# First edge network: one chain of roots, roots in nine operations, picks earlier on VectorE, and TensorE's loop hint in mid-turn

## The chip, the cores and the metric

One Trainium2 chip, of which the kernel uses one core. The metric is the device time of one execution in microseconds (us). TensorE (PE) multiplies matrices, and its weight loads are kept apart as PEld; VectorE (DVE), ScalarE (ACT) and GpSimd (POOL) work on tiles in on-chip memory; SyncE (SP) issues most DMAs. Each engine runs its own list of instructions in order and waits on semaphores that other engines raise.

## The reference

The program runs four graph networks one after the other on a graph of 12,500 nodes and 412,500 edges, each behind a layer norm and a relu and each added to the node states. The change concerns the third one, and the inverse roots of all layer norms:

```python
def _mlp(x, w0, b0, w1, b1):
    return jax.nn.silu(x @ w0 + b0) @ w1 + b1

def _ln(x, g, b):
    m = jnp.mean(x, axis=-1, keepdims=True)
    v = jnp.var(x, axis=-1, keepdims=True)
    return (x - m) * jax.lax.rsqrt(v + LN_EPS) * g + b
...
n = _ln(_mlp(node_feat, node_enc_w0, ...), node_enc_g, node_enc_beta)
e = _ln(_mlp(edge_feat, edge_enc_w0, ...), edge_enc_g, edge_enc_beta)
for s in range(S):                     # S = 2
    ce = jnp.concatenate([e, n[senders], n[receivers]], axis=-1)
    e = e + _ln(_mlp(ce, edge_blk_w0[s], ...), edge_blk_g[s], edge_blk_beta[s])
    agg = jax.ops.segment_sum(e, receivers, num_segments=num_nodes)
    n = n + _ln(_mlp(jnp.concatenate([n, agg], axis=-1), ...), ...)
```

The width D is 64.

## The kernel before

Node work is done in node passes (five units of nodes side by side), edge work in edge passes over 104 blocks of 3968 edges, each held in 128 lanes by 35 columns. The edges have been sorted by target beforehand, so that gathers and sums become products with 0/1 matrices. `sorted_mlp` is an edge network and runs twice. The first run (`enc`, round 0) does two networks on each block: the encoder of the edge features (stage 0), and the first update (stage 1). Columns are worked on in five groups (`PARTS5`): four of 8 columns and one of 3.

A block passes through three bodies of a software pipeline. In body k the engines work on block k in stage 0 (`new`), on block k-1 in stage 1 (`main`) and on block k-2 in what comes behind (`out_`). For stage 0, TensorE turns the edge features (`attr_`, L2331), multiplies (`hidden0`, L2342; `out0`, L2351); VectorE adds the bias (`leave0`, L2029), ScalarE squares, VectorE sums the squares (`var0`, L2044) and takes the inverse roots (`roots0`, L2110). In the next body VectorE scales with them (`norm0`, L1997), TensorE turns the result (`first_`, L2361), gathers node data into the hidden sums with the picks (`gather`, L2386 and L2393), and multiplies again (`hidden1`, `out1`, L2426); VectorE again adds the bias (`leave1`, L2038), sums squares (`var1`, L2049), takes roots (`roots`, L2100) and, one body later, scales (`norm1`, L2004). TensorE sums by target (`sums`, L2453) and closes a body with `carry` (L2459 and 35 one-column matmuls, L2461).

`picks` (L1989, L1990) makes a group's 0/1 matrices on VectorE from rows that SP loads (`load_rows` loads those of groups 0 and 1 of block k when `picks` of group 1 of block k-1 is done); `windows` (L2055 to L2061) splits a node window into three bf16 parts. Groups 0 and 1 of block k are picked in body k, groups 2 to 4 in body k+1. In VectorE's `body_enc` the order is written out by hand, in steps s = 0 to 7; the lines at the end of a body:

```python
if new and s == NG:                    # NG = 5
    windows(k, x, before)
    picks(k, x, 0, before)
if new and s == NG + 1:
    picks(k, x, 1, before)
...                                    # behind the steps:
roots0(k, before)
var1(k - 1, y, 4)
roots(k, before)
```

The inverse root of a variance is one scaling (`tensor_scalar`) and then `newton`: a bit shift and a subtraction for a first guess, and three rounds of Newton's step with three operations each. Each operation waits for the one before it (`vr` counts them), on a tile `stat` of 70 columns, 35 for stage 0 and 35 for stage 1. `node_newton` is the same for five node units in turn. In stage 1 `ps_o1` is a single bank (`NB` = 1), so `out1` of a group waits until `leave1` of the group before has emptied it.

`in_pairs` writes out the first six bodies and then a loop whose turn holds two of them; `hint_back_edge` puts a prefetch hint for the branch back at the head of each turn. There are 49 turns.

Of the kernel before, what the change touches and what calls it, by code (L numbers as in the profile page):

```python
# [45 lines left out]
RSQRT_STEPS = 12  # L46
# [41 lines left out]
def in_pairs(eng, n, delay, body):  # L88

    assert n % 2 == 0 and n > 6  # L90
    for k in range(6):
        body(k, k % 2, k)
    with eng.bass.Fori(3, n // 2, engines=[eng.engine], hint_back_edge=True) as j:
        body(j * 2, 0, 6)
        body(j * 2 + 1, 1, 6)
    for k in range(n, n + delay):
        body(k, k % 2, 6)
# [13 lines left out]
def _gnn(nc, ctx, ins, out):  # L111
# [436 lines left out]
    def newton(dve, chain, p, i, value, out_, t):  # L548
# [5 lines left out]
        dve.tensor_scalar(t.bitcast(I32), value.bitcast(I32), 1, None, ALU.logical_shift_right).then_inc(chain.sem, 1)  # L554
        dve.wait_ge(chain.sem, chain.at(names[1], i))
        dve.tensor_scalar(out_.bitcast(I32), t.bitcast(I32), -1.0, float(0x5F3759DF), ALU.mult, ALU.add).then_inc(chain.sem, 1)
        for r in range(3):
            dve.wait_ge(chain.sem, chain.at(names[2 + 3 * r], i))
            dve.scalar_tensor_tensor(out=t, in0=out_, scalar=-0.5, in1=value, op0=ALU.mult, op1=ALU.mult).then_inc(chain.sem, 1)
            dve.wait_ge(chain.sem, chain.at(names[3 + 3 * r], i))  # L560
            dve.tensor_tensor(t, t, out_, ALU.mult).then_inc(chain.sem, 1)
            dve.wait_ge(chain.sem, chain.at(names[4 + 3 * r], i))
            dve.scalar_tensor_tensor(out=out_, in0=t, scalar=1.5, in1=out_, op0=ALU.add, op1=ALU.mult).then_inc(chain.sem, 1)
# [1172 lines left out]
    def sorted_mlp(st, name, rnd):  # L1736
# [40 lines left out]
        vr = Chain(shared("mlp_rsqrt_v"), again * 2 * RSQRT_STEPS * (BLOCKS + 1), (rsqrt_names("dev0") if enc else []) + rsqrt_names("dev"))  # L1777
# [75 lines left out]

        UNIT0_ROOT = f"dev0_rsqrt{RSQRT_STEPS - 1}"

# [102 lines left out]
        def vector(dve):  # L1958
# [144 lines left out]
            def roots0(k, before):  # L2103
                if inside(k):
                    dve.wait_ge(v0.sem, v0.end(k))
                if before:
                    dve.wait_ge(vr.sem, vr.at(UNIT0_ROOT, k - 1))
                    dve.wait_ge(vu.sem, vu.end(k - 1))
                v, r, w = (stat[:, n, 0:CELLS] for n in (1, 0, 2))
                dve.tensor_scalar(v, v, 1.0 / D, EPS, ALU.mult, ALU.add).then_inc(vr.sem, 1)  # L2110
                newton(dve, vr, "dev0", k, v, r, w)
# [209 lines left out]
        def tensor(pe):  # L2321
# [172 lines left out]
            in_pairs(pe, BLOCKS, 2, body)  # L2494
# [568 lines left out]
    def node_newton(dve, q, ready, p, i, value, out_, t):  # L3063
# [3 lines left out]
        for u in range(K):  # L3067
            dve.wait_ge(*ready(u, names[1], i))
            dve.tensor_scalar(t(u).bitcast(I32), value(u).bitcast(I32), 1, None, ALU.logical_shift_right).then_inc(q[u].sem, 1)
        for u in range(K):  # L3070
            dve.wait_ge(*ready(u, names[2], i))
            dve.tensor_scalar(out_(u).bitcast(I32), t(u).bitcast(I32), -1.0, float(0x5F3759DF), ALU.mult, ALU.add).then_inc(q[u].sem, 1)
        for r in range(3):
            for u in range(K):
                dve.wait_ge(*ready(u, names[3 + 3 * r], i))
                dve.scalar_tensor_tensor(out=t(u), in0=out_(u), scalar=-0.5, in1=value(u), op0=ALU.mult, op1=ALU.mult).then_inc(q[u].sem, 1)
            for u in range(K):
                dve.wait_ge(*ready(u, names[4 + 3 * r], i))
                dve.tensor_tensor(t(u), t(u), out_(u), ALU.mult).then_inc(q[u].sem, 1)
            for u in range(K):  # L3080
# [501 lines left out]
```

## Time and profile before

| | |
|---|---|
| median of three runs | 18172.39 us (18166.81 to 18178.23) |
| profiled execution | 18176.88 us |
| its span | 18175.2 us |
| busy: PE, PEld | 14091.7 us (78%), 12229.2 us (67%) |
| busy: DVE, ACT, POOL | 13399.8 us (74%), 7133.0 us (39%), 4607.0 us (25%) |
| granted TensorE clock, mean | 0.814 of full speed |

The span is the time from the first to the last instruction of one profiled execution. The shares of the span are means over stages with different limits, so the stage that the change touches is read by itself: the first edge network runs from about 7290 to 12530 us. The clock is a share of 2.4 GHz, and 0.5 stands for 1.2 GHz. Idle time of an engine is listed with what released it; "issue" is idle time for which the profile shows no wait. Starts of instructions on VectorE can lie a little ahead of the end of the one before.

### The profile page before, as it was taken

To read this page: it belongs to the slowest core of one execution; us is meant where nothing else is said; L and a number is where in the kernel's file an instruction comes from. 1 tells how busy PE (TensorE), PEld (TensorE's weight loads), DVE (VectorE), ACT (ScalarE), POOL (GpSimd) and SP (SyncE) were. 2 spreads that over 40 slices of the span, in tenths; PEclk is the share of its full clock that TensorE was granted. 3 is DMA by queue.
4 is the path that set the end of the run, shared out by engine and by line. 5 is a ranking of instruction groups with operands and counts; after the bars stand their busy time and mean duration, and the time that the engine had idled before them with its cause. 6 is when DMAs were issued, how large, how long until landed. Compare 5 with 4: busy or idle time off the path is not lost. (4 is left out here: it accounts for less than half of the span.)

```text
span 18175.2 us, 508933 instructions
## 1 busy us (share of the span) xinstructions
PE 14091.7 (78%) x180600; PEld 12229.2 (67%) x180600; DVE 13399.8 (74%) x32882; ACT 7133.0 (39%) x15316; POOL 4607.0 (25%) x4403
## 2 busy tenths in 40 slices
PE   1676677677667995899999999997699999946565
PEld 0566666666656994777777777776577777736565
DVE  2888888888857995656666666665677777769899
ACT  0444445444432332344444444443344444411111
POOL 0677777777741110011111111110000000001111
PEclk9666666666657996999999999998899999967676
DMA  1122222222213551444444444443344444427566
GB/s 58 53 59 59 58 57 59 59 59 58 59 48 112 156 157 56 107 110 110 110 110 110 110 110 111 110 110 83 108 151 151 151 152 152 144 70 210 169 210 178
DMA packets 1347425, 1956.50 MB, mean 108 GB/s; under 512 B 705453, under 2 KB 923252, under 8 KB 1306316
## 3 DMA queue, kind: packets, MB, share of 16 engines
q1 hardware_dynamic: 1046674, 1621.50, 28.8%
q0 software_dynamic: 209664, 186.01, 7.2%
q10 hardware_dynamic: 90300, 137.10, 2.0%
q8 instruction: 666, 10.91, 0.2%
q14 instruction: 121, 0.99, 0.0%
HBM read 1443.57 MB, written 501.97 MB: 107 GB/s over the span
## 5 line engine op out<-in xcount | busy, mean ns | idle before, releaser
L809 POOL DMA_INDIRECT records<-e_sort_rec,e_sort_index x3224 | 3293.2, 1021 | 1351.1 <-issue 921.2
L2393 PEld LDWEIGHTS e_s_ps_h<-e_s_pick,e_s_parts 128*64 128x64 bf16 x61776 | 2044.1, 116 | 215.7 <-issue 67.6
L2393 PE MATMUL e_s_ps_h<-e_s_pick,e_s_parts 128*64 128x128 bf16 x61776 | 2095.7, 227 | 13.7 <-issue 13.6
L1146 PE MATMUL e_sort_acc<-e_sort_thirds,e_sort_hot 128*128 128x48 f32 x6864 | 1488.7, 414 | 301.0 <-DVE e_sort_hot L973 301.0
L1146 PEld LDWEIGHTS e_sort_acc<-e_sort_thirds,e_sort_hot 128*128 128x128 f32 x6864 | 1472.0, 332 | 331.6 <-DVE e_sort_hot L973 331.6
L2512 POOL DMA_DIRECT2D states<-e_s_second_t x520 | 457.8, 880 | 4603.1 <-ACT e_s_second_t L2241 4531.4
L2029 DVE TENSOR_TENSOR e_s_unit<-e_s_ps_o,lane_out 128x512 f32<-128x512 f32 (+1 forms) x520 | 324.0, 623 | 1720.8 <-PE e_s_ps_o L2351 1720.8
L1989 DVE TENSOR_SCALAR e_s_pick<-e_s_rows,lane_below 128x1024 bf16<-128x1024 bf16 (+1 forms) x3120 | 1178.9, 434 | 232.3 <-PE e_s_ps_h L2393 208.3
L2426 PE MATMUL e_s_ps_o<-w_eblk,e_s_act 128*128 128x128 f32 x7488 | 1018.8, 277 | 210.6 <-DVE e_s_unit L2038 210.6
L2503 POOL DMA_INDIRECT e_s_spill<-send,e_s_lists x208 | 218.5, 1050 | 3677.0 <-PE e_s_ps_h L2415 2757.2
L2426 PEld LDWEIGHTS e_s_ps_o<-w_eblk,e_s_act 128*128 128x128 f32 x7488 | 952.3, 192 | 276.9 <-DVE e_s_unit L2038 230.4
L1063 ACT ACTIVATE e_sort_away<-iota,e_sort_slots 128x128 f32<-128x128 f32 x3640 | 1107.5, 388 | 10.1
L1125 PE MATMUL e_sort_y<-e_sort_window,e_sort_turned 128*128 128x128 f32 x6448 | 997.9, 325 | 11.6 <-DVE e_sort_prod L937 7.5
L1125 PEld LDWEIGHTS e_sort_y<-e_sort_window,e_sort_turned 128*128 128x128 f32 x6448 | 952.3, 234 | 44.6 <-DVE e_sort_prod L937 21.6
L2386 PE MATMUL e_s_ps_h<-e_s_to_hot,e_s_window 128*64 128x512 bf16 (+2 forms) x6240 | 866.9, 383 | 110.0 <-DVE e_s_to_hot L1990 96.1
L2214 ACT ACTIVATE e_s_act<-e_s_ps_h,col_eenc 128x512 f32<-128x512 f32 (+1 forms) x520 | 335.3, 645 | 1533.6 <-PE e_s_ps_h L2342 1533.6
L2453 PE MATMUL e_s_ps_sum<-e_s_unit,e_s_wide 128*128 128x128 f32 x7280 | 899.3, 275 | 0.1
L1111 PE MATMUL e_sort_turn<-ident,e_sort_hot_d 128*128 128x128 bf16 x3224 | 491.6, 306 | 506.0 <-ACT e_sort_turned L1032 498.8
L1400 PE MATMUL e_s_g<-e_s_parts,e_s_pick 128*128 128x48 bf16 x20592 | 768.3, 205 | 120.9 <-DVE e_s_pick_own L1296 64.7
L2453 PEld LDWEIGHTS e_s_ps_sum<-e_s_unit,e_s_wide 128*128 128x128 f32 x7280 | 855.1, 192 | 0.7 <-issue 0.7
L2248 ACT ACTIVATE e_s_act<-e_s_ps_h,col_state 128x512 f32<-128x512 f32 (+1 forms) x1040 | 663.4, 638 | 462.3 <-PE e_s_ps_h L2412 257.5
L1691 PE MATMUL e_s_psp<-e_s_wide,e_s_product 128*128 128x128 f32 x7280 | 839.3, 276 | 3.6 <-DVE e_s_product L1591 3.1
(546 smaller groups left out, 31707.8 us busy)
## 6 DMA issues: line engine op xcount, KB each, us to landing
e_s_rows<-rows_d SPq DMA_DIRECT2D x312, 1088.0 KB, 5.3
e_s_hot<-hots_d SPq DMA_DIRECT2D x520, 560.0 KB, 3.7
e_s_to_rows<-rows_d SPq DMA_DIRECT2D x208, 608.0 KB, 5.7
e_s_rows<-rows_d SPq DMA_DIRECT2D x208, 544.0 KB, 4.3
e_s_rows<-rows_d SPq DMA_DIRECT2D x208, 512.0 KB, 5.2
e_s_to_rows<-rows_d SPq DMA_DIRECT2D x208, 512.0 KB, 6.0
states<-e_s_first_t ACTq DMA_DIRECT2D x416, 256.0 KB, 2.1
states<-e_s_second_t POOLq DMA_DIRECT2D x416, 256.0 KB, 4.0
```

What stands on the lines that cost most here:

```text
L809: pool.indirect_dma_start(records, bass.IndirectOffsetOnAxis(ap=index[x][:, t:t + 1], axis=0), rec[x][:, t, :], None,).then_inc(written[x] ...
L1063: last = act.activation(away[:, n - c, :], iota128[:, :], ACT.Square, scale=-1.0, bias=slots[x][:, n, 1:2])
L1125: mm = pe.matmul(ps_y[j % 2][0:LANES, (n - t) * AF:(n - t + 1) * AF], turned[x][:, n, :], window[x][:, :], start=True, stop=True)
L1146: mm = pe.matmul(acc[sum_bank(c)][:, sum_at(c)], hot[:, c, :], thirds[:, c, :, :].rearrange("p h f -> p (h f)"), start=False, stop=last an ...
L1400: mm = pe.matmul(ps_g[g][:, at:at + 3 * F], pick[x][:, h, c * LANES:(c + 1) * LANES], parts[:, SPAN * c + h, :, :].rearrange("p r f -> p ( ...
L1691: mm = pe.matmul(ps_spread[:, 0:LANES], product[x][:, c].rearrange("p a f -> p (a f)"), wide[:, c * LANES:(c + 1) * LANES], start=c == 0, ...
L1989: dve.tensor_scalar(pick[p][:, h, 0:(f - c) * LANES], rows_[:, c * LANES:f * LANES], lane_below[:, h:h + 1], None, ALU.is_equal).then_inc( ...
L2248: act.activation(act1[p][:, 0:turned(s)], hidden_bank(x, s)[:, 0:turned(s)], ACT.Silu, bias=(col_state if enc else col_state1)[:, :]).then ...
L2386: pe.matmul(halves[half][:, 0:n_ * LANES], window[:, r, 1, :], to_pairs[:, half, 0:n_, :], start=r == 0, stop=False, skip_group_check=True)
L2393: mm = pe.matmul(halves[half][:, j * LANES:(j + 1) * LANES], parts[:, SPAN * c + h, r, :], pick[p][:, h, (c - c0) * LANES:(c - c0 + 1) * L ...
L2426: mm = pe.matmul(ps_o1[p % NB][:, j * LANES:(j + 1) * LANES], act1[p][:, j * LANES:(j + 1) * LANES], W[f"eblk1{rnd}"][:, :], start=enc, st ...
L2453: mm = pe.matmul(ps_sum[:, 0:2 * D if enc else D], wide[s][:, (c - c0) * LANES:(c - c0 + 1) * LANES], units_of(x, c), start=c == 0, stop=F ...
```

## The change

Three things change.

The inverse root is written in eight operations behind the scaling instead of eleven (`RSQRT_STEPS` 12 to 9): the first guess is one operation, then one step of a higher order and one Newton step. That holds for `newton` and for `node_newton`, so for both edge networks and all node passes.

In the first edge network `roots0` and `roots` become `both_roots`, one chain on all 70 columns at the body's end, behind the last sum of squares; `norm0` and `norm1` wait for its end. And `windows` and the `picks` of groups 0 and 1 move up to the end of step 4.

TensorE's loop there has its hint between the two bodies of a turn instead of at its head.

```diff
-def in_pairs(eng, n, delay, body):
+def in_pairs(eng, n, delay, body, hint_between=False):
...
+            j = nc.snap(turn, min_val=3, max_val=n // 2 - 1)
+            body(j * 2, 0, 6)
+            hint = eng.mark_branch_hint_location()
+            body(j * 2 + 1, 1, 6)
+            nc.regs_alu(turn, turn, 1, op=ALU.add)
+            eng.br_lt(turn, n // 2, on_true=f"{name}_turn", on_false=f"{name}_end").branch_hint(hint)
...
     def newton(dve, chain, p, i, value, out_, t):
...
-        dve.tensor_scalar(t.bitcast(I32), value.bitcast(I32), 1, None, ALU.logical_shift_right).then_inc(chain.sem, 1)
+        dve.tensor_scalar(out_.bitcast(I32), value.bitcast(I32), -0.5, float(0x5F3759DF), ALU.mult, ALU.add).then_inc(chain.sem, 1)
         dve.wait_ge(chain.sem, chain.at(names[1], i))
-        dve.tensor_scalar(out_.bitcast(I32), t.bitcast(I32), -1.0, float(0x5F3759DF), ALU.mult, ALU.add).then_inc(chain.sem, 1)
-        for r in range(3):
...
+        dve.tensor_tensor(t, out_, value, ALU.mult).then_inc(chain.sem, 1)
...
+        dve.scalar_tensor_tensor(out=t, in0=t, scalar=-10.0 / 3, in1=t, op0=ALU.add, op1=ALU.mult).then_inc(chain.sem, 1)
...
             def norm0(k, x, s):
...
-                    dve.wait_ge(vr.sem, vr.at(UNIT0_ROOT, k))
+                    dve.wait_ge(vr.sem, vr.end(k))
...
-            def roots0(k, before):
+            def both_roots(k, before):
                 if inside(k):
                     dve.wait_ge(v0.sem, v0.end(k))
+                if mains(k, before):
+                    dve.wait_ge(v1.sem, v1.end(k - 1))
                 if before:
-                    dve.wait_ge(vr.sem, vr.at(UNIT0_ROOT, k - 1))
+                    dve.wait_ge(vr.sem, vr.end(k - 1))
                     dve.wait_ge(vu.sem, vu.end(k - 1))
-                v, r, w = (stat[:, n, 0:CELLS] for n in (1, 0, 2))
+                if outs(k, before):
+                    dve.wait_ge(vw.sem, vw.end(k - 2))
+                v, r, w = (stat[:, n, :] for n in (1, 0, 2))
...
-                    if new and s == NG:
+                    if new and s == NG - 1:
                         windows(k, x, before)
                         picks(k, x, 0, before)
-                    if new and s == NG + 1:
                         picks(k, x, 1, before)
-                if new or main:
-                    roots0(k, before)
                 if main:
                     var1(k - 1, y, 4)
                 if new or main:
-                    roots(k, before)
+                    both_roots(k, before)
...
-            in_pairs(pe, BLOCKS, 2, body)
+            in_pairs(pe, BLOCKS, 2, body, hint_between=enc)
```

What stands where, on VectorE in a turn's first body, before: the picks of group 0, then `leave0` of group 4 (128x192) and `leave1` of group 3, then the picks of group 1 and `leave1` of group 4. ISA and REGISTER_ALU rows are register work for the waits.

```order
L1983 ISA
L1989 TENSOR_SCALAR e_s_pick<-e_s_rows,lane_below 128x1024 x3
L1990 TENSOR_SCALAR e_s_to_hot<-e_s_to_rows,lane 128x1024
L2025 REGISTER_ALU
L2027 REGISTER_ALU
L2029 TENSOR_TENSOR e_s_unit<-e_s_ps_o,lane_out 128x192
L2038 TENSOR_TENSOR e_s_unit<-e_s_ps_o,lane_out 128x512
L2044 TENSOR_REDUCE e_s_stat<-e_s_sq 128x8
L2049 TENSOR_REDUCE e_s_stat<-e_s_sq 128x8
L1989 TENSOR_SCALAR e_s_pick<-e_s_rows,lane_below 128x1024 x3
L1990 TENSOR_SCALAR e_s_to_hot<-e_s_to_rows,lane 128x1024
L2038 TENSOR_TENSOR e_s_unit<-e_s_ps_o,lane_out 128x192
```

The same place now (line numbers of the changed kernel: L2006 and L2007 are the picks, L2046 `leave0`, L2055 `leave1`):

```order
L2006 TENSOR_SCALAR e_s_pick<-e_s_rows,lane_below 128x1024 x3
L2007 TENSOR_SCALAR e_s_to_hot<-e_s_to_rows,lane 128x1024
L2042 REGISTER_ALU
L2044 REGISTER_ALU
L2046 TENSOR_TENSOR e_s_unit<-e_s_ps_o,lane_out 128x512
L2055 TENSOR_TENSOR e_s_unit<-e_s_ps_o,lane_out 128x512
L2061 TENSOR_REDUCE e_s_stat<-e_s_sq 128x8
L2066 TENSOR_REDUCE e_s_stat<-e_s_sq 128x8
L2042 REGISTER_ALU
L2044 REGISTER_ALU
L2046 TENSOR_TENSOR e_s_unit<-e_s_ps_o,lane_out 128x192
L2055 TENSOR_TENSOR e_s_unit<-e_s_ps_o,lane_out 128x512
```

The picks of group 1 (and, ahead of them, those of group 0 and the windows) now stand ahead of `leave0` of group 3, and nothing stands between the last four bias additions but sums.

On VectorE at the body's end, before: the end of the first chain, the last sum of squares and the start of the second chain.

```order
L562 REGISTER_ALU
L563 SCALAR_TENSOR_TENSOR e_s_stat<-e_s_stat 128x35
L2049 TENSOR_REDUCE e_s_stat<-e_s_sq 128x3
L2094 ISA
L2100 TENSOR_SCALAR e_s_stat<-e_s_stat 128x35
L553 REGISTER_ALU
L554 TENSOR_SCALAR e_s_stat<-e_s_stat 128x35
```

The same place now, the last sums of squares (L2061, L2066) and the start of the one chain:

```order
L2061 TENSOR_REDUCE e_s_stat<-e_s_sq 128x3
L2066 TENSOR_REDUCE e_s_stat<-e_s_sq 128x8
L2066 TENSOR_REDUCE e_s_stat<-e_s_sq 128x3
L2122 ISA
L2124 ISA
L2131 TENSOR_SCALAR e_s_stat<-e_s_stat 128x70
L567 ISA
L568 TENSOR_SCALAR e_s_stat<-e_s_stat 128x70
```

The two chains of 35 columns have become one of 70 behind all sums.

On TensorE at the head of a turn, before (L93 is the loop):

```order
L2461 MATMUL e_s_ps_sum<-ones_lane,e_s_hot 128x1 x35
L93 UNCONDITIONAL_BRANCH
L93 BRANCH_PREFETCH_HINT
L93 ISA
L2328 ISA
L2331 MATMUL e_s_ps_h<-ident,e_s_lists 128x128 x2
```

And now in the middle of a turn, between the `carry` of the first body (L2477, L2479) and `attr_` of the second (L2349):

```order
L2477 MATMUL e_s_ps_sum<-e_s_merged,e_s_shift 128x64
L2479 MATMUL e_s_ps_sum<-ones_lane,e_s_hot 128x1 x35
L101 BRANCH_PREFETCH_HINT
L2349 MATMUL e_s_ps_h<-ident,e_s_lists 128x128 x2
L2349 MATMUL e_s_ps_h<-ident,e_s_lists 24x128
```

The hint has moved by one body, half a turn; TensorE's matmuls keep their order.

## Rows read from the trace of the kernel before

**Rows 1.** Busy time by stretch: from:to, length, each engine's busy, clock, DMA.
```profile
7290.00:12530.00 5240.00, 4743.04 (x61724) 4100.59 (x61725) 3164.89 (x8715) 2283.41 (x3927) 559.74 (x615) 0.94 0.44 109
```

**Rows 2.** Waits of PE, 7290 to 12530: total us, times, longest.
```profile
PE e_s_ps_u L2361 <- DVE e_s_unit L1997: 250.8, 104, 4.9
PE e_s_ps_o L2426 <- DVE e_s_unit L2038: 209.8, 103, 2.8
...
PE e_s_ps_h L2331 <- issue: 13.8, 48, 0.4
PE e_s_ps_h L2393 <- issue: 13.6, 15, 1.2
```

**Rows 3.** Timeline of PE, 9019 to 9037: start, us, instruction, [idle before].
```profile
9019.11 1.06 PE L2351 MATMUL e_s_ps_o<-w_eenc,e_s_act 128*128 128x128 f32 x8
...
9023.43 1.06 PE L2426 MATMUL e_s_ps_o<-w_eblk,e_s_act 128*128 128x128 f32 x8
9026.52 0.71 PE L2426 MATMUL e_s_ps_o<-w_eblk,e_s_act 128*128 128x128 f32 x4 [2.03 <-DVE e_s_unit L2038]
...
9032.80 1.16 PE L2342 MATMUL e_s_ps_h<-e_s_attr_t,w_pairs 128*128 128x128 f32 x8
9036.65 0.66 PE L2361 MATMUL e_s_ps_u<-ident,e_s_unit 128*128 128x128 f32 x4 [2.68 <-DVE e_s_unit L1997]
```

**Rows 4.** Timeline of DVE over the same end of a block.
```profile
9020.36 0.69 DVE L2029 TENSOR_TENSOR e_s_unit<-e_s_ps_o,lane_out 128x512 f32<-128x512 f32 x1 [4.47 <-PE e_s_ps_o L2351]
...
9022.89 0.22 DVE L2055 CAST e_s_window<-e_s_window_in 128x128 bf16<-128x128 f32 x1
...
9025.52 0.35 DVE L2029 TENSOR_TENSOR e_s_unit<-e_s_ps_o,lane_out 128x192 f32<-128x192 f32 x1
9025.79 0.68 DVE L2038 TENSOR_TENSOR e_s_unit<-e_s_ps_o,lane_out 128x512 f32<-128x512 f32 x1
...
9027.57 1.27 DVE L1989 TENSOR_SCALAR e_s_pick<-e_s_rows,lane_below 128x1024 bf16<-128x1024 bf16 x3
...
9029.15 0.35 DVE L2038 TENSOR_TENSOR e_s_unit<-e_s_ps_o,lane_out 128x192 f32<-128x192 f32 x1
...
9030.27 0.17 DVE L2110 TENSOR_SCALAR e_s_stat<-e_s_stat 128x35 f32<-128x35 f32 x1
...
9032.86 0.34 DVE L2049 TENSOR_REDUCE e_s_stat<-e_s_sq 128x3 f32<-128x192 f32 x1
...
9035.90 0.69 DVE L1997 TENSOR_TENSOR e_s_unit<-e_s_unit,e_s_stat 128x512 f32<-128x512 f32 x1
...
9037.81 0.22 DVE L2084 TENSOR_TENSOR e_s_rest<-e_s_rest,e_s_scaled 128x64 f32<-128x64 f32 x1
```

**Rows 5.** Two short stretches (columns of rows 1), and one gather at either clock.
```profile
9028.00:9031.00 3.00, 3.00 (x36) 1.83 (x35) 2.90 (x11) 0.88 (x4) 0.00 (x0) 0.50 0.54 126
9038.10:9041.40 3.30, 3.30 (x68) 3.30 (x64) 3.30 (x8) 0.01 (x1) 0.00 (x0) 0.50 0.00 0
9037.90 3.80 PE L2393 MATMUL e_s_ps_h<-e_s_pick,e_s_parts 128*64 128x128 bf16 x72
9047.81 2.18 PE L2393 MATMUL e_s_ps_h<-e_s_pick,e_s_parts 128*64 128x128 bf16 x72
```

**Rows 6.** Timeline of PE at the head of another turn, 8470 to 8475.
```profile
8470.09 0.54 PE L2331 MATMUL e_s_ps_h<-ident,e_s_lists 128*128 128x128 f32 x3 [0.26 <-issue]
...
8473.31 1.58 PE L2393 MATMUL e_s_ps_h<-e_s_pick,e_s_parts 128*64 128x128 bf16 x49 [1.24 <-issue]
```

**Rows 7.** DVE in a node pass (timeline), and one group of the whole span.
```profile
308.61 0.44 DVE L3076 SCALAR_TENSOR_TENSOR n_v<-n_v 125x4 f32<-125x4 f32 x5
308.97 0.44 DVE L3079 TENSOR_TENSOR n_v<-n_v 125x4 f32<-125x4 f32 x5
L3069 DVE TENSOR_SCALAR n_v<-n_v 125x4 int32<-125x4 int32 x175 | 15.5, 158 | 0.0
```

**Rows 8.** A wait of PE in the second edge network, 12990 to 15920.
```profile
PE e_s_ps_h L2386 <- DVE e_s_to_hot L1990: 16.1, 35, 0.6
```

More of the change, by code:

```diff
@@ L45 @@
 EPS = 1e-5
-RSQRT_STEPS = 12
+RSQRT_STEPS = 9
 class Chain:
@@ L92, in in_pairs @@
         body(k, k % 2, k)
-    with eng.bass.Fori(3, n // 2, engines=[eng.engine], hint_back_edge=True) as j:
-        body(j * 2, 0, 6)
-        body(j * 2 + 1, 1, 6)
+    if hint_between:
+        nc, name = eng.bass, f"pairs_{eng.bass.next_id()}"
+        turn = nc.alloc_registers(f"{name}_j", engines=[eng.engine])
+        nc.regs_mov(turn, 3)
+        nc.br(f"{name}_turn", engines=[eng.engine])
+        with nc.body(f"{name}_turn", valid_engines=[eng.engine]):
+            j = nc.snap(turn, min_val=3, max_val=n // 2 - 1)
[4 more added lines that the diff above has]
+            eng.br_lt(turn, n // 2, on_true=f"{name}_turn", on_false=f"{name}_end").branch_hint(hint)
+        nc.switch_bb(f"{name}_end")
+    else:
+        with eng.bass.Fori(3, n // 2, engines=[eng.engine], hint_back_edge=True) as j:
+            body(j * 2, 0, 6)
+            body(j * 2 + 1, 1, 6)
     for k in range(n, n + delay):
@@ L1776, in sorted_mlp @@
         v1 = Chain(shared("mlp_var1_v"), again * len(LEFT) * BLOCKS, LEFT if enc else [f"var{g}" for g in G_ALL])
-        vr = Chain(shared("mlp_rsqrt_v"), again * 2 * RSQRT_STEPS * (BLOCKS + 1), (rsqrt_names("dev0") if enc else []) + rsqrt_names("dev"))
+        vr = Chain(shared("mlp_rsqrt_v"), again * RSQRT_STEPS * (BLOCKS + 1), rsqrt_names("dev"))
         vx = chain(shared("mlp_window_v"), ["part0", "less0", "part1", "part2"])
@@ L3068, in node_newton @@
             dve.wait_ge(*ready(u, names[1], i))
[L3069 removed]
+            dve.tensor_scalar(out_(u).bitcast(I32), value(u).bitcast(I32), -0.5, float(0x5F3759DF), ALU.mult, ALU.add).then_inc(q[u].sem, 1)
         for u in range(K):
             dve.wait_ge(*ready(u, names[2], i))
[L3072 removed]
@@ L3073, in node_newton @@
[L3073 to L3080, printed above, removed]
-                dve.wait_ge(q[u].sem, q[u].at(names[4 + 3 * r], i))
-                dve.scalar_tensor_tensor(out=out_(u), in0=t(u), scalar=1.5, in1=out_(u), op0=ALU.add, op1=ALU.mult).then_inc(q[u].sem, 1)
+            dve.tensor_tensor(t(u), out_(u), value(u), ALU.mult).then_inc(q[u].sem, 1)
@@ new lines, in node_newton @@
+        for u in range(K):
+            dve.wait_ge(*ready(u, names[3], i))
+            dve.tensor_tensor(t(u), t(u), out_(u), ALU.mult).then_inc(q[u].sem, 1)
+        for u in range(K):
+            dve.wait_ge(*ready(u, names[4], i))
+            dve.scalar_tensor_tensor(out=t(u), in0=t(u), scalar=-10.0 / 3, in1=t(u), op0=ALU.add, op1=ALU.mult).then_inc(q[u].sem, 1)
+        for u in range(K):
+            dve.wait_ge(*ready(u, names[5], i))
+            dve.scalar_tensor_tensor(out=out_(u), in0=t(u), scalar=5.0, in1=out_(u), op0=ALU.add, op1=ALU.mult).then_inc(q[u].sem, 1)
@@ new lines, in node_newton @@
+        for u in range(K):
+            dve.wait_ge(*ready(u, names[6], i))
+            dve.scalar_tensor_tensor(out=t(u), in0=out_(u), scalar=-0.5 * 0.375 ** 3, in1=value(u), op0=ALU.mult, op1=ALU.mult).then_inc(q[u].sem, 1)
+        for u in range(K):
+            dve.wait_ge(*ready(u, names[7], i))
+            dve.tensor_tensor(t(u), t(u), out_(u), ALU.mult).then_inc(q[u].sem, 1)
+        for u in range(K):
+            dve.wait_ge(*ready(u, names[8], i))
+            dve.scalar_tensor_tensor(out=out_(u), in0=t(u), scalar=1.5 * 0.375, in1=out_(u), op0=ALU.add, op1=ALU.mult).then_inc(q[u].sem, 1)
```

20 lines of the change are left out of this document (12 added, 8 removed).

## The prediction, made before the run

> **What bounds the kernel now.** The stage to read is the first edge network, from 7290 to 12530 us of the span. Its row in the table by stretches [rows 1] shows TensorE busy for 4743 of 5240 us at a mean granted clock of 0.94, VectorE for 3165 and ScalarE for 2283. So TensorE sets the pace, and two things hold it up: idle time, and time at the lower of its two clock levels. The list of who waited for whom [rows 2] names the idle time: 250.8 us before the first transposes of a block (L2361, `first_`) for VectorE's scaling L1997 (`norm0`), 209.8 us before the output matmuls L2426 (`out1`) for VectorE's L2038 (`leave1`), and some 14 us twice for "issue". There are 104 blocks of 50 us, and each wait comes once in a block.
>
> TensorE's timeline over one block's end [rows 3] shows where both lie. `out1` of group 3 ends at 9023.43 + 1.06 = 9024.49; `out1` of group 4, which uses the same bank, starts at 9026.52 after 2.03 us idle. The next block's first gather and hidden products end at 32.80 + 1.16 = 9033.96, and `first_` starts at 9036.65 after 2.68 us idle. VectorE's timeline of the same stretch [rows 4] shows why. It waits 4.47 us up to 9020.36, and then everything comes at once: windows and the picks of group 0 (9022.89 to 9025.52) stand ahead of `leave0` of group 4 and `leave1` of group 3 (9025.79), the picks of group 1 (9027.57 to 9029.15) ahead of `leave1` of group 4. Then two chains of twelve dependent operations run one after the other, from 9030.27 to 9032.86 and, behind a reduction, up to 9035.90. Only then can L1997 run. The first chain belongs to the scaling that TensorE waits for; the second does not, but stands ahead of it in the order.
>
> **What the change does, part by part.** *Windows and picks moved.* They take 9025.52 - 9022.89 = 2.63 and 9029.15 - 9027.57 = 1.58, together 4.21 us, and now stand ahead of `leave0` of group 3, in the 4.47 us for which VectorE waits anyway [rows 4]. So they cost nothing as long as that gap is there; the cover is thin (0.26 us), but what is queued behind, `leave0` of 3 and `leave1` of 2, is asked for by TensorE more than a microsecond later (`out0` of 4 and `out1` of 3 start behind 9022), so that a small overrun is hidden too. The picks' data are loaded (`load_rows`) when those of the block before have been used, some 40 us ahead of the new place; that wait moves by only 5 us of 50.
>
> What it buys: `leave1` of 3 runs as soon as its matmuls end. From `out0` of 3 ending (9019.11 + 1.06 = 9020.17) to VectorE's start (9020.36) is 0.19 us [rows 3, 4], the operation takes 0.68 and TensorE starts 0.05 behind it. So 0.92 us of the 2.03 stay, since both groups share a bank, and 1.11 go: 103 times, **114 us**.
>
> *One chain of roots in nine operations.* From L2110 at 9030.27 to L1997 at 9035.90 are 5.63 us. Now stands there: the reduction (0.34) and nine operations on 70 columns. An operation on 35 takes 2.59/12 = 0.216 from start to start (9030.27 to 9032.86), and the first of them lasts 0.17 where one on 64 columns (L2084) lasts 0.22 [rows 4]: 0.05 more for 29 columns, so for 35 more I take 0.26, and 2.34 for nine, 2.7 in all. With `leave1` of 4 earlier by 1.11 and without the 1.58 of picks ahead of it, L1997 starts 5.6 us earlier, about 9030.3, and is done at 9031.0. TensorE arrives, with its first wait shorter by 1.11, at 9032.9, or about a microsecond earlier if the gather ahead of it runs at the high clock. So the wait before `first_` falls away, with one to two microseconds of cover: **250 us**. What is late next there is TensorE itself.
>
> *The clock.* In the stage it is 0.94, so some 12% of 5240, about 600 us, runs at 1.2 GHz and the rest at 2.4. Two such stretches are in [rows 5], one just behind each of the two idle times. The 72 matmuls for a group's picks last 2.18 us at the high level and 3.80 at 9037.90, behind the second wait. At most half of the slow time, 300 us, can come back. The second wait goes, and with it its stretch: 3.80 - 2.18 = 1.62, and if every other block has it, as one of the two block starts that I read, 84 us; I take 60. The first wait is halved, but the 35 one-column matmuls at the block's end (L2461) stay: between 0 and 200 us, of which I take 60, near the lower end, because an idle microsecond is left there. **120 us**, bounds 0 and 300.
>
> *TensorE's hint.* In turns whose start ran at the high clock, the gather behind the back edge stops once at its 23rd matmul, 1.24 us "issue" in [rows 6]; 15 such stops make the 13.6 us of [rows 2]. In slow turns the code arrived in time. A faster turn meets that stop in each of 49 turns: 49 x 1.2 - 14 = **-45 us**, if the hint's place doesn't change it; +14 if it cures it. No row shows a hint in the middle. I take the -45. Taking the hint off the head can save at most the 0.28 us idle of each back edge (13.8 us in 48); I take 0.
>
> *Other places.* The same nine operations stand in the node passes, five units side by side. A row of five takes 308.97 - 308.61 = 0.36 us [rows 7], 175/5 = 35 chains lose three rows each, and nothing runs beside them: the passes are one chain through VectorE, TensorE and ScalarE. **38 us.** In the second edge network the chain is 35 columns as before and loses three operations, 0.65 us per block; of TensorE's waits only the 16.1 us for L1990 [rows 8] stand behind it. Between 0 and 16, since TensorE's next wait can take it over: **8 us**.
>
> Sum: 114 + 250 + 120 - 45 + 38 + 8 = 485. The profiled execution took 18176.9 us (span 18175.2), 4.5 above the median of the three runs. 18176.9 - 485 = 17691.9, less 4.5: **17688 us**.
>
> **Rivals.** *The clock stays as slow as it is.* For it: the one-column matmuls and an idle microsecond remain, and a slow stretch stands behind the first wait, which only shrinks. Against it: part of the slow stretches plainly follows the wait that goes. Without the 120: 17808 us.
>
> *The hint cures the stop and the clock comes back.* Then -45 becomes +14 and 120 becomes 210, since no stop at the turn's start pulls the clock down: 17688 - 59 - 90 = 17539 us. For it: one stop per turn always at the same matmul looks like code that arrives late. Against it: the stop lies behind the head, not at it.
>
> *The back edge loses its code.* Before, it costs TensorE 0.28 us, so the head of the loop is there when the branch is taken. If a hint given half a turn ahead leaves it unfetched, the turn starts 3.2 us late: from the back edge at 8470.09 to the arrival of the next code at 8473.31 is the one such time in the trace [rows 6]. With a slow stretch behind it (3.80 against 2.18 for one gather [rows 5], and half as much again in what stands around it: 2.5) a miss costs 5.7 us a turn, 279 us in 49 turns. One miss instead of the late stop: 17688 - 45 + 279 = 17922 us. The Trainium skill, "Runtime: NRT & Kernel Launch", section "Instruction fetch mechanics", says that a taken branch to code outside the part held on chip waits for a fetch; by that rule alone every back edge would already pay. The trace of before doesn't agree: 0.28 us per edge, and a stop only 2 us behind it. No run here yet shows it for a hint in another place.
>
> *Slower than before.* The same mechanism, more than once in a turn: the hint in the middle fetches the head in place of the code that comes next, and TensorE misses at the mark, at the back edge and at the code behind the head. At 279 us for each miss per turn, against the gain without the late stop of 530, it decides from 1.9 misses on; two give 18201 us (29 above before), three 18480. For it: the loop's code is streamed, as the late stop shows. Against it: the back edges of before are clean.
>
> *The moved picks don't fit.* If VectorE's gap shrinks with the faster block, `leave1` of 3 is late again and the 114 us are lost: 17802 us, on the side of the first rival.
>
> **How the numbers follow.** Forecast (17610 to 17770) 0.55; clock as slow, or picks that don't fit, 0.19; hint cures and clock comes back 0.14; one miss per turn 0.08; two misses or more 0.04. The range 17560 to 17850 holds the forecast, the first rival and a third of the second. About 0.2% is what a measurement of this kernel can tell from no change, 36 us: faster 0.95, same 0.02 (two misses), slower 0.03 (three).
>
> **What would show it.** In the profile after: VectorE's 4.47 us gap ahead of L2029 is filled with windows and picks; the wait before the second `out1` is near 0.9 us; the wait list no longer has the one before `first_`, or has it with tens of us; the stage's clock is above 0.94 and its length about 4800 us; the node passes are shorter by 38 us in all. "Issue" before the gather's matmuls tells of the hint: near 60 us if the stop stays, near 0 if cured, above 150 at a miss. The prediction is wrong if TensorE's wait for VectorE's scaling stays, if a new "issue" wait appears at the head or the mark, or if slow stretches grow.

## The result, and the profile after

The changed kernel takes 17701.64 us (median of four runs, 17695.5 to 17705.92), the kernel before beside it 18171.61: a ratio of 0.974, 95% interval 0.9725 to 0.9754. The forecast was 17688 us. The span of the profiled execution went from 18175.2 to 17699.5 us, 475.7 less.

The first edge network by itself, in the table by stretches (from:to, length, busy time of PE, PEld, DVE, ACT and POOL with the number of instructions, granted clock, DMA share, GB/s), from TensorE's first to its last matmul there. First the kernel before:

```profile
7293.90:12563.40 5269.50, 4769.03 (x61982) 4124.42 (x61983) 3174.75 (x8755) 2298.78 (x3952) 564.75 (x621) 0.94 0.44 109
```

and the changed kernel:

```profile
7263.70:12130.90 4867.20, 4621.00 (x61982) 4030.58 (x61983) 2938.89 (x7180) 2284.25 (x3952) 587.53 (x622) 0.97 0.48 118
```

The stage is 402.3 us shorter. TensorE runs the same 61982 matmuls, so its 148.0 us less of busy time are the clock's: 0.94 became 0.97. The other 254.3 us are idle time: 5269.5 - 4769.0 = 500.5 before, 4867.2 - 4621.0 = 246.2 now. The list of TensorE's waits in the stage (us in total, times, longest) says which, against [rows 2]:

```profile
PE e_s_ps_h L2411 <- issue: 107.0, 48, 3.5
PE e_s_ps_o L2444 <- DVE e_s_unit L2055: 80.0, 102, 0.9
PE e_s_ps_h L2349 <- issue: 42.0, 48, 1.2
PE e_s_ps_u L2379 <- DVE e_s_unit L2014: 0.8, 1, 0.8
```

The wait before the first transposes (`first_`, L2379, was L2361) has gone, and the one before the output matmuls (L2444, was L2426) fell from 209.8 to 80.0. But the two entries marked "issue" grew: before the gather's matmuls (L2411, was L2393) from 13.6 us in 15 turns to 107.0 in 48, behind the back edge (L2349, was L2331) from 13.8 to 42.0. They took back 122 of the 380 us.

VectorE at a block's end (timeline: start, us, instruction, [idle before]), which answers to [rows 4]:

```profile
9024.02 1.27 DVE L2006 TENSOR_SCALAR e_s_pick<-e_s_rows,lane_below 128x1024 bf16<-128x1024 bf16 x3
...
9027.53 0.69 DVE L2046 TENSOR_TENSOR e_s_unit<-e_s_ps_o,lane_out 128x512 f32<-128x512 f32 x1 [0.26 <-PE e_s_ps_o L2369]
...
9031.70 0.69 DVE L2055 TENSOR_TENSOR e_s_unit<-e_s_ps_o,lane_out 128x512 f32<-128x512 f32 x1 [0.38 <-PE e_s_ps_o L2444]
...
9034.99 0.20 DVE L2131 TENSOR_SCALAR e_s_stat<-e_s_stat 128x70 f32<-128x70 f32 x1
...
9037.33 0.69 DVE L2014 TENSOR_TENSOR e_s_unit<-e_s_unit,e_s_stat 128x512 f32<-128x512 f32 x1
```

The picks fill the gap in which VectorE waited 4.47 us, and 0.26 us of it are left. `leave1` of group 3 waits for its matmuls now, not they for it. The one chain runs from 9034.99 to 9037.33, 2.34 us, and the scaling follows at once.

TensorE's timeline behind a back edge, which answers to [rows 6]:

```profile
9080.47 0.54 PE L2349 MATMUL e_s_ps_h<-ident,e_s_lists 128*128 128x128 f32 x3 [0.71 <-issue]
9080.94 0.84 PE L2404 MATMUL e_s_ps_h<-e_s_to_hot,e_s_window 128*64 128x512 bf16 x6
9081.61 0.83 PE L2411 MATMUL e_s_ps_h<-e_s_pick,e_s_parts 128*64 128x128 bf16 x23
9084.89 1.91 PE L2411 MATMUL e_s_ps_h<-e_s_pick,e_s_parts 128*64 128x128 bf16 x49 [2.44 <-issue]
9086.73 2.08 PE L2360 MATMUL e_s_ps_h<-e_s_attr_t,w_pairs 128*128 128x128 f32 x8
9088.60 0.97 PE L2379 MATMUL e_s_ps_u<-ident,e_s_unit 128*128 128x128 f32 x4
```

It is the stop of before, at the same matmul, but 2.44 us long instead of 1.24, and nearly every turn has it. Behind it L2360 takes 2.08 us where it took 1.16 [rows 3]: the granted clock is 0.50 from 9086.8 to 9088.6 us, the lower level, and 1.00 just ahead of the stop.

### The profile page after: what moved, and what is told of

Its sections match the earlier page's. It is cut to its first block and busy times, and to the rows that moved or that the text cites. A ratio compares the mean times of both kernels' runs of the same rounds, so it can differ in the third digit from the quotient of the medians.

```text
span 17699.5 us, 504368 instructions
## 1 busy us (share of the span) xinstructions
PE 13912.2 (79%) x180289; PEld 12124.8 (69%) x180600; DVE 13068.0 (74%) x30392; ACT 7125.3 (40%) x15316; POOL 4621.6 (26%) x4403
## 3 DMA queue, kind: packets, MB, share of 16 engines
q8 instruction: 666, 10.91, 0.3%
## 5 line engine op out<-in xcount | busy, mean ns | idle before, releaser
L2411 PEld LDWEIGHTS e_s_ps_h<-e_s_pick,e_s_parts 128*64 128x64 bf16 x61776 | 1965.7, 113 | 298.7 <-issue 137.0
L2411 PE MATMUL e_s_ps_h<-e_s_pick,e_s_parts 128*64 128x128 bf16 x61776 | 2028.9, 223 | 108.7 <-issue 108.7
L2006 DVE TENSOR_SCALAR e_s_pick<-e_s_rows,lane_below 128x1024 bf16<-128x1024 bf16 (+1 forms) x3120 | 1179.1, 434 | 372.2 <-PE e_s_ps_h L2411 350.7
L2046 DVE TENSOR_TENSOR e_s_unit<-e_s_ps_o,lane_out 128x512 f32<-128x512 f32 (+1 forms) x520 | 324.9, 625 | 1421.0 <-PE e_s_ps_o L2369 1420.7
L2444 PE MATMUL e_s_ps_o<-w_eblk,e_s_act 128*128 128x128 f32 x7488 | 1015.1, 276 | 98.2 <-DVE e_s_unit L2055 81.6
L2444 PEld LDWEIGHTS e_s_ps_o<-w_eblk,e_s_act 128*128 128x128 f32 x7488 | 949.6, 191 | 147.9 <-DVE e_s_unit L2055 101.4
L2404 PE MATMUL e_s_ps_h<-e_s_to_hot,e_s_window 128*64 128x512 bf16 (+2 forms) x6240 | 824.0, 367 | 90.9 <-DVE e_s_to_hot L2007 78.2
L1419 PEld LDWEIGHTS e_s_g<-e_s_parts,e_s_pick 128*128 128x128 bf16 x20592 | 750.5, 112 | 138.1 <-issue 70.2
```

The lines of the kernel that those rows point to most:

```text
L1419: mm = pe.matmul(ps_g[g][:, at:at + 3 * F], pick[x][:, h, c * LANES:(c + 1) * LANES], parts[:, SPAN * c + h, :, :].rearrange("p r f -> p ( ...
L2006: dve.tensor_scalar(pick[p][:, h, 0:(f - c) * LANES], rows_[:, c * LANES:f * LANES], lane_below[:, h:h + 1], None, ALU.is_equal).then_inc( ...
L2404: pe.matmul(halves[half][:, 0:n_ * LANES], window[:, r, 1, :], to_pairs[:, half, 0:n_, :], start=r == 0, stop=False, skip_group_check=True)
L2411: mm = pe.matmul(halves[half][:, j * LANES:(j + 1) * LANES], parts[:, SPAN * c + h, r, :], pick[p][:, h, (c - c0) * LANES:(c - c0 + 1) * L ...
L2444: mm = pe.matmul(ps_o1[p % NB][:, j * LANES:(j + 1) * LANES], act1[p][:, j * LANES:(j + 1) * LANES], W[f"eblk1{rnd}"][:, :], start=enc, st ...
```

## The experiments

Three questions: what each part is worth alone, why the two waits for "issue" grew, and whether the hint has to do with it. Medians of each kernel and of the kernel before beside it on the same chip. "Loop at slot n" says where TensorE's loop starts in its code, counted from the start of a piece of 256 instructions.

| kernel | us | kernel before | ratio, 95% interval |
|---|---|---|---|
| the change | 17701.64 | 18171.61 | 0.974 (0.9725 to 0.9754) |
| before, nine operations | 17930.88 | 18184.02 | 0.986 (0.9843 to 0.9876) |
| before, one chain | 17917.47 | 18184.02 | 0.9853 (0.9837 to 0.987) |
| before, picks earlier | 17960.46 | 18184.02 | 0.9873 (0.9857 to 0.989) |
| before, hint in mid-turn | 18198.48 | 18184.02 | 1.0008 (0.9999 to 1.0018) |
| before, loop at slot 0 | 18186.31 | 18177.1 | 1.0004 (0.9994 to 1.0014) |
| changed, hint at the head | 17671.97 | 18179.66 | 0.9721 (0.9705 to 0.9737) |
| changed, no hint | 17838.52 | 18179.66 | 0.9814 (0.9798 to 0.983) |
| changed, loop at slot 0 | 17468.6 | 18179.66 | 0.961 (0.9594 to 0.9626) |
| the same, hint at the head | 17469.08 | 18179.66 | 0.961 (0.9594 to 0.9626) |
| changed, loop at slot 100 | 17680.68 | 18177.1 | 0.9723 (0.9707 to 0.9739) |
| slot 0, two products exchanged | 17422.62 | 18177.1 | 0.9583 (0.9567 to 0.9599) |

### The hint's place

The changed kernel with the hint back at the head:

```diff
-            in_pairs(pe, BLOCKS, 2, body, hint_between=enc)
+            in_pairs(pe, BLOCKS, 2, body)
```

> The changed kernel with one part undone: TensorE's hint stands at the head of the turn again, as in the kernel before. Theory A (where the loop's code lies decides when it arrives, not the hint's place): the wait at the back edge stays near 0.9 us and the stop at the gather's 23rd matmul near 2.3 us a turn, and the time stays at 17702, within 20 us. Theory B (the hint in mid-turn is too early, or its fetch is lost, and that is why both waits grew against the kernel before): the back edge falls back to 0.28 us and the stop to 1.2 us, together 1.6 us in 48 turns = 79 us, with up to 60 us of clock behind it: 17570 to 17625.

17671.97 us. Its waits in the stage:

```profile
PE e_s_ps_h L2411 <- issue: 89.9, 53, 4.1
PE e_s_ps_h L2349 <- issue: 42.3, 48, 1.3
```

The back edge waits as long with the hint at the head (42.3) as in mid-turn (42.0), so theory B, which wanted 14 there and a stop of half the size, falls. The 30 us less are more than theory A's 20; 17 of them are the smaller stops. The intervals of the two ratios overlap, so that part isn't settled. (In 6 of these 48 turns the head's code was fetched 6 us ahead of the branch and the head was on time, against one turn with the hint in mid-turn; whether the hint's place does that isn't shown.) The reverse, the kernel before with the hint in mid-turn alone:

> The kernel before with one part of the change alone: TensorE's hint in the middle of the turn. Theory A (the hint's place moves nothing; what moves the code's arrival is how long TensorE works on the last piece of code): back edge near 0.28 us and about 14 stops of 1 us as before, 18172 within 20 us. Theory B (mid-turn is the worse place): back edge 0.9 us and a stop near 2.2 us in every turn: 48 x 2.5 = 120 us more less what the wait for VectorE's scaling right behind takes over (that wait is 1.6 us at the median there): 18200 to 18290.

18198.48 us beside 18184.02, which is close to theory B's 18200, so the waits have to decide: those for "issue" are 10.3 us in 9 turns and 7.1 us at back edges, no more than before. Theory A. Both pairs lean to the same side, mid-turn being 14 and 30 us slower, neither clear of noise. And no hint at all:

```diff
-            hint = eng.mark_branch_hint_location()
...
-            eng.br_lt(turn, n // 2, on_true=f"{name}_turn", on_false=f"{name}_end").branch_hint(hint)
+            eng.br_lt(turn, n // 2, on_true=f"{name}_turn", on_false=f"{name}_end")
```

> The changed kernel without any hint in TensorE's loop of the first edge network. Theory A (with the hint the head is fetched when the turn's last piece of code is entered; without it the code behind the loop is fetched there): each back edge waits for a whole fetch, about 2.5 to 3.2 us instead of 0.9, and the stop behind it stays: 48 x 2 = 96 us and some clock, 17790 to 17900. Theory B (the hint in mid-turn does nothing by the end of the turn): the same time as the changed kernel, 17702 within 20 us.

17838.52 us, 137 more than the changed kernel, within theory A's range. The back edge now waits 3.6 us:

```profile
PE e_s_ps_h L2348 <- issue: 172.5, 48, 4.7
PE e_s_ps_h L2410 <- issue: 57.8, 44, 3.5
```

The stop, which theory A let stay, fell from 107.0 to 57.8 us: behind so late a head the first 23 matmuls of the gather run at the lower clock (0.50 in one such place, 9043.3 to 9046.8 us), the stop begins 3.6 us behind the head's first matmul where the changed kernel has 2.0 (medians), and the code has more time. So the hint matters, but where in the turn it stands does not, as far as these runs can tell. The count of code fetches on the page (queue, packets, MB, share of the DMA engines) says what the hint does. First the changed kernel, then the one without a hint:

```profile
q8 instruction: 666, 10.91, 0.3%
```
```profile
q8 instruction: 713, 11.68, 0.3%
```

10.91 MB in 666 packets are 16.4 KB each, and 47 pieces more are fetched in 48 back edges: without the hint each turn fetches a piece for nothing, by all appearance the one that stands behind the loop. The Trainium skill, "Runtime: NRT & Kernel Launch", section "Instruction fetch mechanics", says that code comes in blocks of 16 KiB (256 instructions), fetched in sequence, and that a taken branch out of the part on chip waits for a fetch. The first agrees with the 16.4 KB, the second with the 3.6 us of this run.

### Where the loop lies in the code

If a turn's last piece is short, little time is left to fetch the head, and if the head's piece is short, little to fetch what follows. So the changed kernel with its loop put at the first of a piece's 256 places:

```diff
+        eng.addr_align(256, offset=0, max_nops=0)
         nc.br(f"{name}_turn", engines=[eng.engine])
```

> The changed kernel, hint in mid-turn, with TensorE's loop shifted in its code by padding ahead of it, so that the loop's first instruction stands at the start of a 16 KiB piece of code and the turn's last piece is longer. Theory A (the code of the head and of what follows it is asked for when the pieces ahead of them are entered, so short pieces leave too little time): the stop at the 23rd matmul (107 us in 48 turns) goes, the back edge falls to about 0.3 us (42 us to 14), and some 70 us of slow clock behind them come back: 17702 - 107 - 28 - 70 = about 17500, range 17440 to 17570. Theory B (the hint's place makes the waits): the back edge's 42 us stay and a stop of the same length stands somewhere behind the head: 17690 to 17710.

17468.6 us, 233 less than the changed kernel, where theory A said 17500. Its stretch, its waits and its code fetches:

```profile
7265.10:11903.60 4638.50, 4533.60 (x61984) 3960.92 (x61984) 2930.36 (x7180) 2282.72 (x3952) 586.44 (x621) 0.99 0.51 124
```
```profile
PE e_s_ps_o L2445 <- DVE e_s_unit L2056: 81.5, 104, 0.9
PE e_s_ps_h L2350 <- issue: 8.2, 48, 0.2
...
PE e_s_ps_h L2412 <- issue: 1.7, 1, 1.7
```
```profile
q8 instruction: 618, 10.13, 0.2%
```

The stop went from 107.0 to 1.7 us and the back edge from 42.0 to 8.2: 139 us. The same matmuls take 87 us less, at a clock of 0.99: a stop had cost its own length and some 60% more behind it. 48 pieces fewer are fetched, one for each back edge: the same turn now lies in one piece less, so the queue is TensorE's. The same with the hint at the head:

> As the kernel with the shifted loop, and the hint at the head of the turn. Theory A: the same time as with the hint in mid-turn, within 20 us, near 17500. Theory B (the hint in mid-turn costs by itself): 30 us or more below the shifted loop with the hint in mid-turn.

17469.08 us, the same. Theory A for both. A third place, with 100 places ahead of the loop in its piece:

```diff
-        eng.addr_align(256, offset=0, max_nops=0)
+        eng.addr_align(256, offset=100, max_nops=0)
```

> The changed kernel with TensorE's loop shifted to another place: its first instruction is the 101st of a 16 KiB piece of 256. Theory A (late code): 156 instructions of the head's piece are left, 84 more than in the changed kernel, whose stop is behind 22 matmuls of the gather; with two instructions for a matmul and its weight load the stop moves to about the 65th matmul (60th to 70th). The turn's last piece is short (about 50 instructions by my count of the turn), so the back edge waits some 2 us, and the stop is about 1.2 us: 48 x 3.2 = 154 us and 40 to 80 of clock on top of the loop at the piece's start (17469): 17660 to 17710. Theory B (the padding or something else than the place helped): 17469 within 20 us, or a stop still at the 23rd matmul.

17680.68 us, within theory A's range. Waits, and one of its stops:

```profile
PE e_s_ps_h L2350 <- issue: 116.0, 48, 2.9
...
PE e_s_ps_h L2412 <- issue: 17.0, 25, 1.6
```
```profile
8895.09 0.36 PE L2412 MATMUL e_s_ps_h<-e_s_pick,e_s_parts 128*64 128x128 bf16 x6 [1.19 <-issue]
```

Six of the gather's 72 matmuls stand behind the stop, so it comes behind the 66th; the theory had the 65th, and 24 of the 25 stops are there (the other is at the loop's end). The back edge waits 2.4 us, since the turn's last piece is now the shortest of the three. So the two waits are code that arrives late.

The trace also holds the start and end of every fetch (queue q8), and these show it directly. In every kernel here with such stops, TensorE goes on 1.4 us behind the end of a fetch (medians 1.40 to 1.44), and a head that is late starts 1.7 to 1.8 us behind the end of its own fetch. The head's fetch starts 6.4 us ahead of the branch back with the loop at slot 0, 1.5 us ahead in the changed kernel, 0.2 us ahead at slot 100, and 1.2 us behind the branch without a hint; with the hint at the head of the turn it is 6.5 us at slot 0 and 1.7 us without the shift. The fetch of the piece behind the head starts 1.1 to 1.2 us behind the branch where the head is on time. That agrees with a piece being asked for when TensorE enters the one ahead of it, though the request itself isn't recorded. Where the head is late, that next fetch starts 2.3 us behind the head's first matmul in the changed kernel (median), where the kernel before has 0.4; with the hint at the head of the turn it is 0.4 us in the 6 turns with the head on time and 2.2 in the other 42. So a late head goes with a still later piece behind it. Why it does isn't shown.

Then the same shift in the kernel before:

> The kernel before with one thing more: TensorE's loop of the first edge network at the start of a 16 KiB piece of code. Theory A (before the change the code was late in a few turns only, and where it wasn't, a wait for VectorE stood behind it anyway): the 13.6 us of stops and up to 9 us at back edges go, part of it into the wait before the first transposes: 18150 to 18184. Theory B (late code cost as much before as after): 233 us less, 17950.

18186.31 us beside 18177.1: no difference beyond noise, as theory A has it (its range ended at 18184). Its stops are gone too (0.8 us of them are left), and the wait for VectorE's scaling, 250.8 us in [rows 2], is 257.8 instead. Late code was nearly free before and costs 233 us after the change.

### The parts alone

The kernel before with the roots in nine operations, in two chains as before (the hunks on `RSQRT_STEPS`, `newton` and `node_newton`):

> The kernel before with the roots in nine operations alone (two chains of 35 columns stay, picks and hint too). Theory A (the wait before the first transposes is one wait that each part shortens until it is gone): 40 chains in the node passes x 1.08 us = 43, second edge network 18, and VectorE's scaling 6 x 0.216 = 1.3 us earlier in a block: 104 x 1.3 = 135 of the 250.8 us, with some 30 us of clock: 18176 - 226 = 17950, range 17900 to 17990. Theory B (the nine operations bring only what the prediction booked for them, 38 + 8, since the second chain stands ahead of the scaling either way): 18110 to 18140.

17930.88 us, 253 less; theory A. Then the one chain on 70 columns, in twelve operations (the hunks on `both_roots`, `norm0`, `vr` and the order at the body's end):

> The kernel before with one chain of roots on 70 columns alone, in twelve operations. Theory A: the stretch from the last sum to the scaling is 0.34 + 12 x 0.24 = 3.2 us instead of 5.6, 2.4 us earlier, as much as the mean of the wait before the first transposes (2.41 us), which goes to a few tenths where it was longest: 200 to 250 us and 30 to 80 of clock: 17850 to 17950. Theory B (the one chain must wait for the last sum of squares, which the first chain didn't; the gain is only one chain's start-up): 18050 to 18150.

17917.47 us, 267 less; theory A. Then windows and picks moved, alone:

> The kernel before with windows and the picks of groups 0 and 1 earlier alone. Theory A: the wait before the second output matmuls goes from 2.03 to 0.78 us (-130 us), and VectorE reaches the scaling 2.7 us earlier while TensorE reaches the transposes 1.25 us earlier, so that wait shrinks by 1.4 us (-150), with 30 to 60 us of clock: 17830 to 17900. Theory B (TensorE's gain at the first wait is handed on to the second, which stands behind twelve plus twelve operations): only the 1.58 us of the second picks are won, 18000 to 18050.

17960.46 us, 224 less: between the theories, 60 us short of A. Waits of TensorE in the stage, with nine operations:

```profile
PE e_s_ps_o L2431 <- DVE e_s_unit L2043: 210.8, 104, 2.8
PE e_s_ps_u L2366 <- DVE e_s_unit L2002: 101.6, 73, 3.3
PE e_s_ps_h L2336 <- issue: 13.3, 48, 0.4
PE e_s_ps_h L2398 <- issue: 12.3, 11, 2.5
```

with the one chain:

```profile
PE e_s_ps_o L2426 <- DVE e_s_unit L2036: 210.9, 104, 2.8
PE e_s_ps_u L2361 <- DVE e_s_unit L1995: 75.9, 71, 2.0
...
PE e_s_ps_h L2393 <- issue: 24.2, 25, 2.4
PE e_s_ps_h L2331 <- issue: 13.6, 48, 0.4
```

and with the picks moved:

```profile
PE e_s_ps_u L2360 <- DVE e_s_unit L1997: 130.7, 60, 3.6
PE e_s_ps_h L2392 <- issue: 92.4, 46, 3.8
PE e_s_ps_o L2425 <- DVE e_s_unit L2038: 81.6, 104, 0.9
...
PE e_s_ps_h L2330 <- issue: 45.8, 48, 1.3
```

The three gains add up to 744 us, the whole change brings 470. In the stage itself the parts are 171, 268 and 208 us shorter, the whole change 402, and two things are counted more than once. The 250 us before the first transposes can go only once, and the parts take 149, 175 and 120 of them: 194 us too many. TensorE's busy time falls by 19, 102 and 72 us, 193 together, where the whole change has 148: 45 too many. The late code is no third such thing, since it comes with one part alone: the picks, with the hint where it was, make both waits for code nearly as large as in the changed kernel, 92.4 and 45.8 us. Nine operations and the one chain leave the back edge at 13 us. The one wait that only the picks shorten is that before the last output matmuls, 2.03 to 0.78 us. It stands just ahead of the back edge, and the head's fetch, which starts 2.9 us ahead of the branch in the kernel before, starts 1.5 us ahead of it with the picks moved (medians): the time that TensorE no longer waits for VectorE there is time that the fetch now lacks.

### One step further

With the loop at slot 0, what is left is 0.78 us before the last output matmuls in every block. They share one bank with group 3, and 0.44 us of other work (`out0` of group 4) stand ahead of group 3's. On top of the loop at slot 0, these two are exchanged, and on VectorE the operations that empty them:

```diff
+                    if main and s == NG:
+                        out1(k - 1, y, s - 2, before - 1)
                     if new and 1 <= s < NG + 1:
                         out0(k, x, s - 1, before)
-                    if main and 2 <= s < NG + 2:
+                    if main and 2 <= s < NG + 2 and s != NG:
                         out1(k - 1, y, s - 2, before - 1)
...
+                    if main and s == NG + 1:
+                        leave1(k - 1, y, s - 3, before - 1)
                     if new and 2 <= s < NG + 2:
                         leave0(k, x, s - 2, before)
-                    if main and s >= 3:
+                    if main and s >= 3 and s != NG + 1:
                         leave1(k - 1, y, s - 3, before - 1)
```

> The kernel with the loop at the start of a piece, and one more exchange: TensorE does the second output product of group 3 ahead of the first one of group 4, and VectorE empties it first. Theory A (what is left before the last output product is the one bank's turnaround): the wait of 0.78 us falls by the 0.44 us of the moved product to 0.34, 46 us in 104 blocks, of which VectorE's scaling, which has 0.25 us of cover now and comes 0.1 to 0.15 us earlier, leaves about 40; with 0 to 30 us of clock: 17400 to 17440. Theory B (VectorE's chain is the bound of the block by now): a wait of 0.3 to 0.5 us before the first transposes takes its place, 17450 to 17480.

17422.62 us, 46 less than the loop at slot 0 alone, and a ratio of 0.9583 to the kernel before: theory A. Stretch and waits:

```profile
7262.50:11850.40 4587.90, 4521.78 (x61983) 3945.65 (x61984) 2920.39 (x7180) 2285.45 (x3952) 586.51 (x621) 1.00 0.51 125
```
```profile
PE e_s_ps_o L2447 <- DVE e_s_unit L2056: 36.5, 105, 1.0
PE e_s_ps_h L2352 <- issue: 10.3, 49, 0.3
```

TensorE is busy for 4521.8 of 4587.9 us at a clock of 1.00. It is the fastest of all the kernels run here, 279 us below the change. Theory B's limit is close, though: in half of the blocks TensorE's first transposes now start 0.06 us behind the end of VectorE's scaling, so this chain is what comes next.

## Why the prediction was right, and where its steps were not

The time was forecast to 14 us, the sum of gains at 485 us against 475.7 in the spans. Not all of its terms were: the gains came out 72 us larger than booked, the one loss 77 us larger.

| term | forecast | measured | from |
|---|---|---|---|
| picks moved: wait before `out1` | -114 | -130 | 209.8 to 80.0 |
| roots: wait before `first_` | -250 | -250 | 250.8 to 0.8 |
| clock in the stage | -120 | -148 | busy, 4769.0 to 4621.0 |
| code arriving late | +45 | +122 | 13.6 + 13.8 to 107.0 + 42.0 |
| node passes | -38 | -56 | spans of TensorE between the stages |
| second edge network | -8 | -18 | 2956.4 to 2938.8 |

*Windows and picks.* Right: they fit into VectorE's gap, with the 0.26 us of cover that the prediction named. The bank's turnaround is 0.78 us instead of 0.92, because VectorE starts 0.03 us behind the matmuls (9030.61 + 1.06 = 9031.67, then 9031.70) and not 0.19:

```profile
9030.61 1.06 PE L2444 MATMUL e_s_ps_o<-w_eblk,e_s_act 128*128 128x128 f32 x8
9032.45 0.71 PE L2444 MATMUL e_s_ps_o<-w_eblk,e_s_act 128*128 128x128 f32 x4 [0.78 <-DVE e_s_unit L2055]
```

That the moved picks don't fit, a rival, didn't come.

*One chain in nine operations.* Right to the hundredth: 2.34 us. The cover was too generous. In the block shown of the changed kernel the scaling ends at 9037.33 + 0.69 = 9038.02 and TensorE comes at 9039.92, but that gather ran partly at the low clock. Where the gather of the changed kernel runs at the high clock, as in 35 of its 53 bodies that don't start a turn, the cover is at most 0.3 us. The same with the loop at slot 0, where TensorE comes at 9055.41 and the scaling ends at 9055.14:

```profile
9055.41 0.60 PE L2380 MATMUL e_s_ps_u<-ident,e_s_unit 128*128 128x128 f32 x4
```
```profile
9054.45 0.69 DVE L2015 TENSOR_TENSOR e_s_unit<-e_s_unit,e_s_stat 128x512 f32<-128x512 f32 x1
```

0.27 us, not one to two. Each part alone left 76 to 131 us of this wait; no two of them were run together, so whether it takes all three isn't shown.

*The clock.* Forecast 120 of at most 300 us, measured 148. Another 87 lay there, held down by the stops for code, as the loop at slot 0 shows. The first rival (the clock stays as slow) is refuted.

*The hint.* This is the step that failed. The text says "A faster turn meets that stop in each of 49 turns: 49 x 1.2 - 14". The number of turns was right (the stop stands in 47 of 48), the size was not: 2.2 us and not 1.2, and the back edge grew from 0.28 to 0.87 us, for which there was no term. I took both sizes from turns in which TensorE waited 2.03 us for VectorE just ahead of the back edge, while the head's code was on its way. The prediction removed that wait in one term and kept what it hid in another: the head's fetch now starts 1.5 us ahead of the branch and not 2.9, the head is late, and the piece behind it is later still. The hint itself, which the prediction put beside this loss, does nothing that can be told from noise. Of the sign that the prediction gave, "issue" before the gather, the 107.0 us lie between its "near 60" for a stop that stays and its "above 150" for a miss. "The hint cures the stop", "the back edge loses its code" and "slower than before", three rivals, didn't come, though the head is a little late in each turn; the price for a lost head, 3.2 us, is borne out by the kernel without a hint (3.6 us), but not the whole: one miss in each turn, with 57.8 us of stops beside it, gives 17838.52 us there, where the rival had 17922.

*Node passes.* 40 chains, not 35: the group in [rows 7] has the five of the third pass under other tiles, in a group of its own. A chain is three rows shorter, 1.08 us, so 43. The remaining 13 us, 7 of them in the fourth pass, I can't place.

*Second edge network.* Forecast "between 0 and 16"; all of the 16.1 us of [rows 8] went (the changed kernel's list of waits there has no such entry), and a little more. Taking 8 was too careful: TensorE's next wait is for another engine's work, and took nothing over.

Seen from outside the forecast is good; inside, two errors of some 70 us cancel, and that the total came within 14 us is luck.

## To carry to other kernels

A wait on an engine hides whatever else is on its way to that engine, its own code included: who takes the wait away has to look at what arrives next, and size it as it is without the cover. Parts that shorten the same wait are not to be added: three edits worth 253, 267 and 224 us alone were worth 470 together. In a loop that TensorE goes through without a pause, the place of the loop's first instruction in its piece of code is worth an experiment, as it was worth nothing in one kernel here and 233 us in another.

## What the runs showed of the hardware

TensorE can run out of code in the middle of a row of matmuls: in the changed kernel a stop of 2.2 us on average stands behind the 23rd matmul of the gather, with the loop at slot 100 one of 0.7 us behind the 66th, so it moves with the loop's place. In the kernel without a hint, where nothing fetches the head early, 4.1 us pass from the branch to the head's first matmul (median): 1.2 to the start of the fetch, 1.1 for the fetch, 1.7 behind it. The Trainium skill, "Runtime: NRT & Kernel Launch", section "Instruction fetch mechanics", says that fetching is hidden because instructions are issued more slowly than code is filled in; the trace differs here, with 107 us of such stops in 48 turns. It differs only near the branch, though: of the eleven pieces that a turn of the changed kernel fetches, the head and the one behind it come late, while all the other pieces show a single wait for "issue" in these 48 turns (1.7 us). And a stop costs more than its length: 139 us of late code in the changed kernel had another 87 us of matmuls at the lower clock behind them.
